# A state space stage written out without its loop, with SP's small transfers one or two a step

## Chip, cores, metric

One core of a Trainium2 chip runs the kernel. The metric is device time in microseconds for one execution, the median of several runs. The engines named below are TensorE (PE), VectorE (DVE), ScalarE (ACT), GpSimd (POOL) and SP, which here only issues DMAs.

## What is computed

An audio tower: three state space layers, each followed (but for the last) by a mean over pairs of positions, then attention, then a mixture of experts. Only the state space layers are touched. Cut to them:

```python
def _ssm_layer(x, A_log, Dp, W_dbc, W_dt, b_dt):      # x: (64, 750, 64), then 375, then 187 positions
    A = -jnp.exp(A_log)
    dbc = jnp.einsum('ble,ce->blc', x, W_dbc)
    delta, Bm, Cm = jnp.split(dbc, [DT_RANK, DT_RANK + N_STATE], axis=-1)   # 1, 64, 64
    delta = jax.nn.softplus(jnp.einsum('blr,er->ble', delta, W_dt) + b_dt)
    dA = jnp.exp(delta[..., None] * A)
    dBx = (delta * x)[..., None] * Bm[:, :, None, :]
    _, hs = jax.lax.associative_scan(combine, (dA, dBx), axis=1)   # h = dA * h + dBx along the positions
    y = jnp.einsum('blen,bln->ble', hs, Cm)
    return y + Dp * x
for i in range(3):
    x = _ssm_layer(x, A_log[i], D[i], W_dbc[i], W_dt[i], b_dt[i])
    if i < 2:
        b, l, d = x.shape
        x = x[:, :l // 2 * 2].reshape(b, l // 2, 2, d).mean(axis=2)
```

Attention over 187 positions and 16 experts with the two best taken follow, on the same 64 x 187 x 64 values.

## The kernel before

**Tiling.** The batch of 64 goes in 32 pairs. The 128 partitions hold 64 states by 2 members of the pair, and the positions lie along the free axis. A *scan step* treats one feature in layer 0 (750 columns), two in layer 1 (2 x 375) and four in layer 2 (4 x 187), so that every scan has 748 or 750 columns and a layer takes 64, 32 or 16 steps.

**Iterations.** One iteration runs layer 0 of pair i, layer 1 of pair i - 1 and layer 2 of pair i - 2: 112 steps, called step 0 to 111 here. There are 36 iterations, 0 to 35; the first and last few lack one or two of the layers. `everywhere` writes iterations 0 to 3 and 31 to 35 out one by one and runs 4 to 30 as a loop of the hardware (`Fori`) on every engine, with counts for the waits worked out in registers.

**One step.** TensorE spreads delta over the states (L831, `stack` by `pick` into `ps_d`, a ring of three), ScalarE makes the decay exp(delta A) in place (L607), GpSimd multiplies the input term by B in place (L737, L740, in `b_x`, a ring of four slots of two steps each), and VectorE scans (L700) into `h`. When 16 features are done (a group; four groups a layer), TensorE contracts the states with C, one segment of 64 positions at a time (L860, into `ps_y`), ScalarE copies it to `y_sb` (L625), and SP stores sets of up to six segments to `y_scratch` in DRAM (L459). The wanted diagonal of it is read again by `load_y` (L479, eight transfers a group: four quarters t by two members b) into `y_nat`.

**The chain.** Between the steps, one operation a step, run the small ones that prepare the operands of a coming layer (`CHAINS`): mean or transposition of x, delta by softplus, its split into three bfloat16 parts (`part`), `ustore` (SP, L431: delta x to `u_rows` in DRAM, from where `load_u`, L446, spreads it over the partitions as `b_x`), `stack` (SP, L418: the three parts to `stack`), and the products for B and C. `last`, `lastout` and `laststore` finish a pair (SP, L491 and L492: to `hidden`). A common counter, `chain_done`, orders them.

**Order.** `iteration_plan` writes one list for an iteration, and each engine runs its own part of it in order. For each step it lists: the load of `b_x` six steps ahead (every second step), GpSimd's product one step ahead, the spread, the segments due, rereads of y whose lag is over, and chain operations that are due (`DELAY`, `AFTER` give steps between them). A reread is listed `FETCH_LAG` steps after the group's last segment. What is left at the end of an iteration is put at the end of its list:

```python
            while to_fetch and to_fetch[0][0] <= 0:
                plan.append(to_fetch.pop(0)[1])
            for waiting in to_fetch:
                waiting[0] -= 1
...
    plan += [job for _, job in to_fetch]
```

SP issues all transfers of this stage from this one queue. `load_u` waits until the slot of the ring has been scanned (`scanned`); `store_set` waits for the copies and, for its first set, for the rereads of the group that used that half of `y_scratch` before (L458); `load_y` waits for the stores of its group. In step numbers, groups of layer 0 have their last segment at 28, 44, 60 and 70, of layer 1 at 78, 86, 94 and 99, of layer 2 at 103, 107, 111 and, in the next iteration, 3.

Of the kernel before, what the change touches and what calls it, by code (L numbers as in the profile page):

```python
# [18 lines left out]
GE = E // GROUPS  # L19
# [14 lines left out]
FETCH_LAG = (6, 6, 5)  # L34
# [15 lines left out]
def chain(k):  # L50
# [17 lines left out]
BY_DMA = ("stack", "ustore", "laststore")  # L68
CHAINS = {0: chain(0), 1: chain(1), 2: chain(2), "keep1": [("keep", 0)], "keep2": [("keep", 0)],
          "last": [("last", 0), ("lastout", 0), ("laststore", 0)]}  # L70
# [4 lines left out]
         "lastout": 1}  # L75
AFTER = {("low", "rest"): 3, ("low", "b"): 3, ("ustore", "stack"): 2, ("stack", "b"): 1, ("keep", "mean"): 3}
# [10 lines left out]
FIRST_FULL, LAST_FULL = 4, PAIRS - 1  # L87
# [132 lines left out]
def iteration_plan(i):  # L220
# [26 lines left out]
    for stage in range(LAYERS):  # L247
# [5 lines left out]
        for slot in range(STEPS[stage]):  # L253
# [31 lines left out]
def state_space_layers(nc, ctx, x, weights, u_rows, scratch, hidden):  # L285
# [68 lines left out]
    STACK_DMAS = 6  # L354
# [21 lines left out]
    def everywhere(eng, iteration):  # L376
# [11 lines left out]
    def _(sp):  # L388
# [8 lines left out]
        def load_x(pair, users=0):  # L397
            frm = [x[pair, b] for b in range(2)]

            if due(users):  # L400
                sp.wait_ge(chain_done, users)
            for b in range(2):
                sp.dma_start(x_nat[:, :, b, :], frm[b]).then_inc(x_loaded, 16)

        load_x(0)

        def stack_operands(i, kind):
# [54 lines left out]
        def load_y(i, stage, g):  # L462
# [5 lines left out]
            for n, count in zip(sets, in_dram):  # L468
                sp.wait_ge(stored[stage][n % 2], count)
            if g == 0:  # L470
                sp.wait_ge(chain_done, used)
            row = SEGS[stage] * CH * GE
            frm = scratch[stage][g % 2].rearrange("p c l e -> (p c l e)")
            for t in range(4):
                for b in range(2):
                    first = (32 * t + 16 * b) * row
                    diagonal = bass.AP(tensor=frm.tensor, offset=frm.offset + first,
                                       ap=[[row + GE, CH], [CH * GE, SEGS[stage]], [1, GE]])
                    sp.dma_start(y_nat[stage][CH * t:CH * t + CH, :, b, g * GE:(g + 1) * GE], diagonal)\  # L479
                      .then_inc(y_loaded[stage][g % 2], 16)  # L480

        def store_hidden(i):
# [3 lines left out]
            parts = [(to[b, 0:full * SEG, :].rearrange("(c q) e -> q c e", q=SEG), to[b, full * SEG:, :])  # L486
                     for b in range(2)]

            sp.wait_ge(chain_done, chained(i, "last", ("lastout", 0)))
            for b, (head, rest) in enumerate(parts):  # L490
                sp.dma_start(head, h_out[:, 0:full, 64 * b:64 * b + 64]).then_inc(h_stored, 16)  # L491
                sp.dma_start(rest, h_out[0:tail, full, 64 * b:64 * b + 64]).then_inc(h_stored, 16)  # L492

        store_u(-1, 0)
        stack_operands(-1, 0)

        def iteration(i):
            for what in iteration_plan(i):
# [4 lines left out]
                elif what[0] == "fetch":  # L503
                    load_y(i - what[2], what[1], what[3])
# [1354 lines left out]
```

## Time and profile before

| what | value |
|---|---|
| median of 3 runs | 9520.58 us (9520.3 to 9522.16) |
| profiled execution, its own time | 9520.55 us |
| its span, first to last instruction | 9518.7 us |
| VectorE busy | 7227.4 us (76%) |
| TensorE busy | 6790.7 us (71%) |
| GpSimd busy | 6176.8 us (65%) |
| ScalarE busy | 5479.8 us (58%) |
| TensorE's granted clock, mean | 0.740 |

Busy times are sums over the instructions of an engine. They are averages over three stages with different limits; the rows below are cut to the state space stage. In a timeline, the number in brackets is the time that the engine stood idle before the row, with what released it; "issue" means that it waited for nothing that the profile shows.

### The profile page before, as it was taken

The numbers are of one execution on the slowest core, as the hardware profiler recorded it, in microseconds if no ns is written. First come the engines' busy times: TensorE is split into PE (matmuls) and PEld (weight loads), VectorE is DVE, ScalarE is ACT, GpSimd is POOL, SyncE is SP. The second block draws the span as 40 slices with busy tenths as digits, with TensorE's granted clock in tenths as the row PEclk, the third lists the DMA queues.
The fourth block names the chain that finished last, engine by engine and source line by source line (L and its number), as shares of the span: only waits on it lengthen the run. The fifth ranks groups of instructions, "written<-read, shape, count | busy, mean of one in ns | idle before, by whom it ended". The sixth has DMA issues, their size and how long they took to land. (4 is left out here: it accounts for less than half of the span.)

```text
span 9518.7 us, 146253 instructions
## 1 busy us (share of the span) xinstructions
PE 6790.7 (71%) x43074; PEld 2754.0 (29%) x43074; DVE 7227.4 (76%) x7063; ACT 5479.8 (58%) x11302; POOL 6176.8 (65%) x4103
## 2 busy tenths in 40 slices
PE   5677767677767776776666777776776577777888
PEld 1222222222222222222222222222222345543333
DVE  6888888888888888888888888888887455555555
ACT  4566666666666666666666666666665344443333
POOL 4788877778877777777778787878886322220000
PEclk7777777777777777777777777778776555567988
DMA  5777777777777777777777777777776333330000
GB/s 168 235 263 250 254 253 243 254 253 252 254 248 251 250 249 252 251 250 251 243 248 253 250 247 253 255 245 257 254 254 213 92 94 93 93 93 14 8 7 7
DMA packets 984053, 1940.52 MB, mean 204 GB/s; under 512 B 588360, under 2 KB 671309, under 8 KB 983197
## 3 DMA queue, kind: packets, MB, share of 16 engines
q1 hardware_dynamic: 983197, 1930.48, 61.9%
q8 instruction: 370, 6.06, 0.3%
q14 instruction: 486, 3.98, 0.1%
HBM read 1459.34 MB, written 438.45 MB: 199 GB/s over the span
## 5 line engine op out<-in xcount | busy, mean ns | idle before, releaser
L700 DVE TENSOR_TENSOR_SCAN h<-ps_d,b_x 128x750 f32<-128x750 f32 (+1 forms) x3584 | 5910.1, 1702 | 1207.4 <-ACT ps_d L607 553.6
L607 ACT ACTIVATE ps_d<-ps_d,decay 128x750 f32<-128x750 f32 (+2 forms) x6144 | 3477.0, 620 | 2418.5 <-PE ps_d L831 2395.0
L737 POOL TENSOR_TENSOR b_x<-b_x,b_in 128x750 f32<-128x750 f32 x2048 | 3294.3, 1647 | 1026.2 <-DMA b_x<-u_rows 841.2
L831 PE MATMUL ps_d<-stack,pick 96*128 96x238 bf16 (+6 forms) x9728 | 2172.4, 337 | 1577.5 <-DVE h L700 1423.4
L740 POOL TENSOR_TENSOR b_x<-b_x,b_in 128x750 f32<-128x750 f32 (+1 forms) x1536 | 2473.8, 1641 | 609.2 <-DMA b_x<-u_rows 607.1
L860 PE MATMUL ps_y<-h,c_out 128*32 128x256 f32 x21504 | 2033.3, 467 | 568.2 <-DVE h L700 347.8
L831 PEld LDWEIGHTS ps_d<-stack,pick 96*128 96x128 bf16 x9728 | 746.9, 105 | 3257.7 <-DVE h L700 2340.6
L625 ACT ACTIVATE y_sb<-ps_y 128x512 f32<-128x512 f32 (+1 forms) x1408 | 825.2, 586 | 214.1 <-PE ps_y L860 205.5
L860 PEld LDWEIGHTS ps_y<-h,c_out 128*32 128x32 f32 x21504 | 507.0, 121 | 1429.4 <-issue 820.0
L1266 POOL TENSOR_TENSOR root<-root,power 96x2 f32<-96x2 f32 x128 | 89.3, 698 | 757.0 <-DVE root L993 757.0
L1607 DVE TENSOR_TENSOR weighted<-ps_m,active 128x375 f32<-128x375 f32 x512 | 258.1, 545 | 310.5 <-ACT active L1489 304.9
L1644 POOL TENSOR_TENSOR root_ffn<-root_ffn,power_ffn 125x3 f32<-125x3 f32 x32 | 27.2, 849 | 711.6 <-DVE root_ffn L993 711.6
L1173 ACT ACTIVATE probsT<-ps_t 96x384 f32<-96x384 f32 (+1 forms) x256 | 124.3, 485 | 416.5 <-PE ps_t L1342 416.5
L1489 ACT ACTIVATE active<-ps_h,b 128x375 f32<-128x375 f32 x512 | 261.5, 568 | 104.8 <-PE ps_h L1662 104.0
L1662 PE MATMUL ps_h<-xT_ffn,w 64*128 64x375 f32 x1024 | 263.5, 594 | 0.0
L779 PEld LDWEIGHTS ps_r<-halver,y_nat 64*128 64x128 f32 (+2 forms) x1152 | 222.2, 279 | 107.4 <-issue 67.7
L1669 PE MATMUL ps_m<-mix_parts,select 112*128 112x375 bf16 x512 | 161.1, 356 | 127.5 <-DVE weighted L1607 114.1
L1342 PE MATMUL ps_t<-ident_att,scores 96*96 96x96 f32 (+1 forms) x1024 | 211.8, 356 | 55.9 <-DVE scores L1242 51.3
L779 PE MATMUL ps_r<-halver,y_nat 64*128 64x32 f32 (+2 forms) x1152 | 246.0, 360 | 0.3
L1699 PE MATMUL ps_o<-weighted,w 128*64 128x375 f32 x1024 | 239.4, 549 | 0.6 <-DVE weighted L1607 0.6
L1275 POOL TENSOR_TENSOR rel_sc<-rel_sc,nothing 96x260 f32<-96x260 f32 (+3 forms) x256 | 230.8, 929 | 13.5 <-ACT rel_sc L1155 13.4
L1166 ACT ACTIVATE scores<-scores,top 96x187 f32<-96x187 f32 x512 | 224.9, 441 | 9.3 <-DVE top L1230 5.2
(158 smaller groups left out, 5626.0 us busy)
## 6 DMA issues: line engine op xcount, KB each, us to landing
b_x<-u_rows SPq DMA_DIRECT2D x1536, 750.0 KB, 5.7
y_scratch<-y_sb SPq DMA_DIRECT2D x384, 768.0 KB, 7.1
b_x<-u_rows SPq DMA_DIRECT2D x256, 748.0 KB, 5.8
spread<-rel_sc SPq DMA_DIRECT2D x128, 423.0 KB
y_scratch<-y_sb SPq DMA_DIRECT2D x128, 384.0 KB, 5.7
pos<-spread SPq DMA_DIRECT2D x128, 280.5 KB
stack<-part SPq DMA_DIRECT2D x192, 93.8 KB, 3.4
y_nat<-y_scratch SPq DMA_DIRECT2D x1024, 12.0 KB, 3.2
```

Of the source, the lines that this page charges most:

```text
L607: last = act.activation(d, d, ACT.Exp, scale=decay[:, stage, e:e + 1])
L625: act.activation(to, ps_y[:, 0:256 * segs], ACT.Copy).then_inc(y_copied, 1)
L700: dve.tensor_tensor_scan(h[:, g % 2, place * wide:(place + 1) * wide], ps_d[:, d_slot(stage, s), 0:wide], b_x[:, slot, half:half + wide], ...
L737: last = pool.tensor_tensor(b_u, b_u, b_in[0][:, 0:n], ALU.mult)
L740: last = pool.tensor_tensor(b_u, b_u, b_in[stage][:, None, 0:n].to_broadcast([128, f, n]), ALU.mult)
L779: last = pe.matmul(ps_r[:, a:a + rows // 2], y_nat[kind - 1][0:rows, c, :, :].rearrange("q b e -> q (b e)"), halver[0:rows, 0:rows // 2], ...
L831: last = pe.matmul(to[:, a:b], pick[:, r, :], stack[stage][:, q, a - j * n:b - j * n], start=True, stop=True)
L860: last = pe.matmul(to.rearrange("p (l e) -> p e l", e=GE), c_out[stage][:, piece, :, :].rearrange("p b l -> p (b l)"), states, start=True, ...
L1489: act.activation(active[:, p % 2, j, :], ps_h[:, p % 2, j, 0:tokens], ACT.Relu, bias=b1[:, e:e + 1]).then_inc(hidden_active, 1)
L1607: dve.tensor_tensor(weighted[:, p % 2, j, :], ps_m[:, j, 0:tokens], active[:, p % 2, j, :], ALU.mult)\
L1662: last = pe.matmul(ps_h[:, p % 2, j, 0:tokens], w1[rows, p, :], xT[rows, place, :], start=True, stop=True)
L1699: last = pe.matmul(ps_o[j * E:(j + 1) * E, 0:tokens], w2[:, 2 * p + j, :], weighted[:, p % 2, j, :], start=p == 0 and j == 1, stop=p == pa ...
```

## The change

The loop is gone: `everywhere` calls all 36 iterations one by one, on every engine, and the waits have constant counts. In SP's part of the plan:

- a reread of y is cut in four, two transfers a step (t = 0 to 3), each `FETCH_LAG` + t steps behind the last segment; the lags are 6, 5, 3, not 6, 6, 5;
- the stack copy of a part takes both members in one transfer, three transfers for six, and the three go one a step, beginning one step after `ustore`;
- the loads of the next pair's x go one a step behind the stack copies of layer 2's chain, not both behind its `ustore`;
- the stores of the result go in two steps, one for each member.

```diff
-FETCH_LAG = (6, 6, 5)
+FETCH_LAG = (6, 5, 3)
...
-    s += [("ustore", 0), ("stack", 0)]
+    s += [("ustore", 0)] + [("stack", p) for p in range(3)]
+    s += [("xload", b) for b in range(2)] if k == 2 else []
...
-BY_DMA = ("stack", "ustore", "laststore")
+BY_DMA = ("stack", "ustore", "xload", "laststore")
...
-          "last": [("last", 0), ("lastout", 0), ("laststore", 0)]}
+          "last": [("last", 0), ("lastout", 0), ("laststore", 0), ("laststore", 1)]}
...
-         "lastout": 1}
-AFTER = {("low", "rest"): 3, ("low", "b"): 3, ("ustore", "stack"): 2, ("stack", "b"): 1, ("keep", "mean"): 3}
+         "lastout": 1, "stack": 1, "xload": 1}
+AFTER = {("low", "rest"): 3, ("low", "b"): 3, ("stack", "b"): 0, ("xload", "b"): 0, ("laststore", "laststore"): 1, ("keep", "mean"): 3}
...
-                    to_fetch.append([FETCH_LAG[job[0]], ("fetch",) + job[:3]])
-            while to_fetch and to_fetch[0][0] <= 0:
-                plan.append(to_fetch.pop(0)[1])
-            for waiting in to_fetch:
-                waiting[0] -= 1
+                    to_fetch += [[FETCH_LAG[job[0]] + t, ("fetch",) + job[:3] + (t,)] for t in range(4)]
+            plan += [job for wait, job in to_fetch if wait <= 0]
+            to_fetch = [[wait - 1, job] for wait, job in to_fetch if wait > 0]
...
-    STACK_DMAS = 6
+    STACK_DMAS = 3
...
-        for i in range(FIRST_FULL):
-            iteration(i)
-        with eng.Fori(FIRST_FULL, LAST_FULL) as i:
-            iteration(i)
-        for i in range(LAST_FULL, ITERATIONS + 1):
+        for i in range(ITERATIONS + 1):
             iteration(i)
...
-            for p in range(3):
-                for b in range(2):
-                    row = 32 * p + 16 * b
-                    sp.dma_start(stack[kind][row:row + 16, :, :], part[64 * b:64 * b + 64, p, 0:n])\
-                      .then_inc(stacked, 16)
+            sp.dma_start(stack[kind][32 * p:32 * p + 32, :, :], part[:, p, 0:n]).then_inc(stacked, 16)
...
-            for n, count in zip(sets, in_dram):
-                sp.wait_ge(stored[stage][n % 2], count)
-            if g == 0:
+            if t == 0:
+                for n, count in zip(sets, in_dram):
+                    sp.wait_ge(stored[stage][n % 2], count)
+            if t == 0 and g == 0:
                 sp.wait_ge(chain_done, used)
...
-            for t in range(4):
-                for b in range(2):
...
+            for b in range(2):
...
-                    if what[1] == 2 and runs(i, 0):
-                        load_x(i + 1, chained(i, 2, ("delta", 0)))
+                elif what[0] == "chain" and what[2][0] == "xload":
+                    if runs(i, 0):
+                        load_x(i + 1, what[2][1], chained(i, 2, ("delta", 0)))
```

## Rows read from the trace of the kernel before

**Rows 1.** Table of stretches: busy us (x instructions), TensorE clock, DMA share, GB/s.
```profile
435.00:7369.00 6934.00, 4896.41 (x33274) 1809.50 (x33273) 5750.42 (x3889) 4415.78 (x8510) 5513.93 (x3467) 0.76 0.75 250
```

**Rows 2.** VectorE by line, 435 to 7369: busy us, mean ns, idle before, releasers.
```profile
L700 DVE TENSOR_TENSOR_SCAN h<-ps_d,b_x 128x750 f32<-128x750 f32 (+1 forms) x3405 | 5618.2, 1702 | 1132.7 <-ACT ps_d L607 538.0 <-POOL b_x L737 448.3 <-POOL b_x L740 132.3
```

**Rows 3.** Timeline of GpSimd, iteration markers (L721): start us, us.
```profile
652.81 0.49 POOL L721 TENSOR_TENSOR kept<-xT 128x187 f32<-128x187 f32 x1
...
876.56 0.49 POOL L721 TENSOR_TENSOR kept<-xT 128x187 f32<-128x187 f32 x1
...
4066.95 0.50 POOL L721 TENSOR_TENSOR kept<-xT 128x187 f32<-128x187 f32 x1
...
4295.47 0.50 POOL L721 TENSOR_TENSOR kept<-xT 128x187 f32<-128x187 f32 x1
```

**Rows 4.** Waits of VectorE and of SP, 4066.95 to 4295.47: total us, times, longest.
```profile
DVE h L700 <- ACT ps_d L607: 27.2, 19, 5.4
DVE h L700 <- POOL b_x L737: 12.7, 4, 5.4
DVE h L700 <- POOL b_x L740: 3.8, 3, 3.1
...
SPq L458 <- DMA y_nat<-y_scratch: 4.0, 1, 4.0
```

**Rows 5.** Timeline of VectorE, one iteration: start us, us, idle before in brackets.
```profile
4059.61 1.72 DVE L700 TENSOR_TENSOR_SCAN h<-ps_d,b_x 128x748 f32<-128x748 f32 x1 [1.06 <-ACT ps_d L607]
4066.77 9.77 DVE L700 TENSOR_TENSOR_SCAN h<-ps_d,b_x 128x750 f32<-128x750 f32 x6 [5.44 <-ACT ps_d L607]
4081.97 19.43 DVE L700 TENSOR_TENSOR_SCAN h<-ps_d,b_x 128x750 f32<-128x750 f32 x12 [5.43 <-POOL b_x L737]
...
4182.46 3.33 DVE L700 TENSOR_TENSOR_SCAN h<-ps_d,b_x 128x750 f32<-128x750 f32 x2 [4.50 <-POOL b_x L737]
4188.32 3.33 DVE L700 TENSOR_TENSOR_SCAN h<-ps_d,b_x 128x750 f32<-128x750 f32 x2 [2.53 <-POOL b_x L737]
...
4282.14 4.93 DVE L700 TENSOR_TENSOR_SCAN h<-ps_d,b_x 128x748 f32<-128x748 f32 x3 [3.14 <-POOL b_x L740]
```

**Rows 6.** Timeline of SP, same iteration: DMA issues merged (x many), start us, us.
```profile
4064.53 7.86 SPq L479 DMA_DIRECT2D y_nat<-y_scratch  x16
4075.34 2.40 SPq L446 DMA_DIRECT2D b_x<-u_rows  x2
...
4165.22 3.85 SPq L479 DMA_DIRECT2D y_nat<-y_scratch  x8
4169.24 1.21 SPq L431 DMA_DIRECT2D u_rows<-t_decay  x2
...
4266.00 4.59 SPq L479 DMA_DIRECT2D y_nat<-y_scratch  x8
4270.76 3.97 SPq L418 DMA_DIRECT2D stack<-part  x6
```

**Rows 7.** DMA issues, 2000 to 6500: xcount, KB each, median us to landing.
```profile
b_x<-u_rows SPq DMA_DIRECT2D x951, 750.0 KB, 5.7
y_scratch<-y_sb SPq DMA_DIRECT2D x236, 768.0 KB, 7.1
...
y_scratch<-y_sb SPq DMA_DIRECT2D x78, 384.0 KB, 5.7
```

**Rows 8.** Timeline of TensorE, first spread of an iteration.
```profile
4063.41 1.43 PE L831 MATMUL ps_d<-stack,pick 96*128 96x512 bf16 x4 [4.59 <-issue]
```

**Rows 9.** Timelines of VectorE and SP, passage from iteration 30 to 31.
```profile
7023.63 1.72 DVE L700 TENSOR_TENSOR_SCAN h<-ps_d,b_x 128x748 f32<-128x748 f32 x1 [1.06 <-ACT ps_d L607]
...
7042.47 9.77 DVE L700 TENSOR_TENSOR_SCAN h<-ps_d,b_x 128x750 f32<-128x750 f32 x6 [5.91 <-POOL b_x L737]
...
7035.41 1.17 SPq L446 DMA_DIRECT2D b_x<-u_rows  x2
```

**Rows 10.** One line, L459 (stores to y_scratch), 2000 to 6500 us.
```profile
DMA to landing us min/median/max: 2.5/6.9/9.7
```

More of the change, by code:

```diff
@@ L395, in _, with load_x, stack_operands @@
             sp.dma_start(dst, src).then_inc(consts_in, 16)
-        def load_x(pair, users=0):
-            frm = [x[pair, b] for b in range(2)]
+        def load_x(pair, b, users=0):
             if due(users):
                 sp.wait_ge(chain_done, users)
-            for b in range(2):
-                sp.dma_start(x_nat[:, :, b, :], frm[b]).then_inc(x_loaded, 16)
-        load_x(0)
-        def stack_operands(i, kind):
+            sp.dma_start(x_nat[:, :, b, :], x[pair, b]).then_inc(x_loaded, 16)
+        for b in range(2):
+            load_x(0, b)
+        def stack_operands(i, kind, p):
             parts = fixed(sp, chained(i, kind, ("reset", 0) if kind else ("low", 1)))
@@ L460, in store_set, with load_y @@
               .then_inc(stored[stage][n % 2], 16)
-        def load_y(i, stage, g):
+        def load_y(i, stage, g, t):
             sets = [(g * SETS[stage] + w) for w in range(SETS[stage])]
@@ L473, in load_y, with store_hidden @@
             frm = scratch[stage][g % 2].rearrange("p c l e -> (p c l e)")
-            for t in range(4):
[L475 to L482, printed above, removed]
+            for b in range(2):
+                first = (32 * t + 16 * b) * row
+                diagonal = bass.AP(tensor=frm.tensor, offset=frm.offset + first,
+                                   ap=[[row + GE, CH], [CH * GE, SEGS[stage]], [1, GE]])
+                sp.dma_start(y_nat[stage][CH * t:CH * t + CH, :, b, g * GE:(g + 1) * GE], diagonal)\
+                  .then_inc(y_loaded[stage][g % 2], 16)
+        def store_hidden(i, b):
             full = LENGTHS[2] // SEG
@@ L485, in store_hidden @@
             to = hidden[i - 3]
-            parts = [(to[b, 0:full * SEG, :].rearrange("(c q) e -> q c e", q=SEG), to[b, full * SEG:, :])
-                     for b in range(2)]
+            head, rest = to[b, 0:full * SEG, :].rearrange("(c q) e -> q c e", q=SEG), to[b, full * SEG:, :]
             sp.wait_ge(chain_done, chained(i, "last", ("lastout", 0)))
-            for b, (head, rest) in enumerate(parts):
-                sp.dma_start(head, h_out[:, 0:full, 64 * b:64 * b + 64]).then_inc(h_stored, 16)
-                sp.dma_start(rest, h_out[0:tail, full, 64 * b:64 * b + 64]).then_inc(h_stored, 16)
+            sp.dma_start(head, h_out[:, 0:full, 64 * b:64 * b + 64]).then_inc(h_stored, 16)
+            sp.dma_start(rest, h_out[0:tail, full, 64 * b:64 * b + 64]).then_inc(h_stored, 16)
         store_u(-1, 0)
-        stack_operands(-1, 0)
+        for p in range(3):
+            stack_operands(-1, 0, p)
         def iteration(i):
@@ L503, in iteration @@
                 elif what[0] == "fetch":
-                    load_y(i - what[2], what[1], what[3])
+                    load_y(i - what[2], what[1], what[3], what[4])
                 elif what[0] == "load":
@@ L636, in iteration @@
                     chain_step(i, what[1], what[2])
-        everywhere(act, iteration)
+        everywhere(iteration)
     @block.vector
@@ L708, in iteration @@
                     chain_step(i, what[1], what[2])
-        everywhere(dve, iteration)
+        everywhere(iteration)
     @block.gpsimd
@@ L748, in iteration @@
                     chain_step(i, what[1], what[2])
-        everywhere(pool, iteration)
+        everywhere(iteration)
     @block.tensor
@@ L874, in iteration @@
                     chain_step(i, what[1], what[2])
-        everywhere(pe, iteration)
+        everywhere(iteration)
 TOKENS = LENGTHS[2]
```

12 lines of the change are left out of this document (6 added, 6 removed).

## The prediction

> **What bounds the kernel now.** I began with the table of stretches [rows 1]: from 435 to 7369 us, 73% of the span, the kernel is in the state space stage, and VectorE is the busiest engine, 5750 of 6934 us. Behind it (attention and experts) no line of the change runs; the 435 us ahead hold start-up and short iterations. Next, the groups by line over the same stretch [rows 2]: nearly all of VectorE's work is the scan at L700, and it sat idle 1132.7 us before scans, 538.0 for ScalarE's decay (L607) and 580.6 for GpSimd's product (L737, L740). That idle time is what the change can win.
>
> Iterations are marked by GpSimd's L721 on 187 columns; in the loop two markers lie 228.5 us apart [rows 3]. In that iteration VectorE waits 27.2 us for ScalarE and 16.5 for GpSimd [rows 4]. Scans back to back have a pitch of 1.61 us (six run from 4066.77 to 4076.54, [rows 5]).
>
> The timeline of VectorE over that iteration [rows 5] shows where: 5.44 us at its start, 5.43 six scans later, 4.50 and 2.53 in its middle, 3.14 near its end; the rest is crumbs for ScalarE. SP's timeline [rows 6] explains all but the first. SP takes its queue in order. A load of b_x may go once its slot of the ring is scanned free, and its unit is needed six scans (9.7 us) later; it takes 0.6 us to issue (1.17 for two, [rows 9]), 5.7 to land [rows 7] and some 1.6 in GpSimd, so about 1.8 us of lateness are free. One burst of eight y_nat rereads (3.9 us, 0.48 each) fits between two loads 3.2 us apart; two together don't. In the middle y_nat x8, u_rows x2, two x loads and stack x6 stand in the queue with one load among them, and VectorE loses 7.0. Near the end it is y_nat x8 and stack x6 back to back, 8.6 us, which cost 3.1. At the end of the plan all that is left over is flushed at once, y_nat x16 in 7.86 us, and the next load goes at 4075.34.
>
> The first stall is another thing: TensorE stood 4.59 us for nothing that the trace shows ("issue") ahead of the iteration's first spread [rows 8], and SP stands 2.95 us between that burst and its load. These are the loop's back edges.
>
> **Straight-line code in the same trace.** Iterations 0 to 3 and 31 on are outside the loop. Entering iteration 31, VectorE goes from its last stage 2 scan (7023.63) to the scan behind the burst (7042.47) in 18.84 us [rows 9]; in the loop it takes 22.36 (4059.61 to 4081.97). Seven pitches are 11.27, so the passage loses 7.6 us and 11.1. Its load goes 10.2 us after the last scan could end (7025.24) against 14.1 in the loop: in both, the loss is that lateness less some 2.6 to 3.0. Iteration 3, straight too, took 223.75 us against 228.5 [rows 3]. So the edge's 5.4 us are worth only 3.5 on VectorE, because the burst behind it then is waited for longer.
>
> **The change, part by part.**
>
> 1. *The loop goes.* Register arithmetic ahead of waits goes with it; iteration 3, which has none, differs by no more than the edge, so I count that at nothing (it lies beside SP's long waits for scans). The edge gives 3.5 us an iteration; bounds 0 and 5.4.
>
> 2. *The flush at the end.* With lag 3 + t in stage 2, the last two quarters of group 1 and all four of group 2 are still left over: 12 transfers for 16. Group 2's must wait for its own store, issued just ahead, and that store waits for the rereads of group 0 (4.0 us a time, [rows 4]). These now go in quarters behind steps 106 to 109 instead of at once behind 108, so they land about 2.5 us earlier, and the store with them. Three pairs of rereads (2.9 us) hide part of its landing (5.7, [rows 7]), some 2 us are waited, and 8 transfers take 3.8. In sum the load goes about 9 us late, VectorE loses 6.4 for 11.1, and the gain with the edge is 4.7 an iteration. Bounds: 1 (the store lands in 9.7, [rows 10], not 5.7) and 7 (nothing waited for the store).
>
> 3. *The middle.* Eight rereads go two a step (0.95 us), then u_rows (1.2), stack copies one a step, x loads one a step. A stack copy now has twice the bytes and rows; no row shows its issue. From below 0.66 (a half-size one, 3.97 / 6, [rows 6]), from above 1.3 (two of them); I take 0.8, nearer the lower end, since a b_x load of 750 KB goes in 0.6. The fullest pair of steps holds a load, four rereads and two stack copies: 0.6 + 1.9 + 1.6 = 4.1 us in 3.2, so a load goes 1 to 2 us late, within what is free. Of 7.0 us I count 6.4 as won; bounds 3 and 7. The chain of stage 2 behind them ends three steps later (step 60, not 57); its first user, stage 1's first product, is fed at step 63: nothing, and 1.6 us for each step by which that is wrong.
>
> 4. *Near the end.* Steps 98 to 101 hold two loads, u_rows, a store, three stack copies and six rereads, some 8 us in 6.4: a load about 2 us late. Of 3.1 us I count 2.4 won; bounds 0 and 3.1.
>
> 5. *Hidden stores in two steps; rereads of stage 1 five steps behind their store.* Five steps are 8.05 us and the store lands in 7.1 [rows 7]: nothing, or under 1 us of SP's time ahead of a load that may be 1.8 late.
>
> Lost cover: TensorE and ScalarE catch up during these stalls, and 27.2 us an iteration already end in ScalarE's decay. I take 1 us more, bounds 0 and 6.
>
> Sum: 4.7 + 6.4 + 2.4 - 1.0 = 12.5 us by the loop's 27 iterations = 338, and about 7 us in each of four full straight ones, 28: 366 us. The profiled execution took 9520.55 (span 9518.7 and 1.9 around it) and the median of the runs is 9520.58, so they are one number. 9520.6 - 366 = 9154; I say 9150.
>
> Of the back edge the row shows 4.59 us of TensorE [rows 8]. The Trainium skill, Advanced Engine Details and Errata, Control Flow Timing, puts a branch at 0.05 to 0.11 us: by it part 1 would be worth 27 x 0.1 = 3 us, an estimate, and the sum would give some 9245. The Trainium skill, Runtime: NRT & Kernel Launch, Instruction fetch mechanics, says that a taken branch to code that isn't in the fetched pages stalls the engine until it is fetched; the trace agrees with this one, by the 4.59 us and by the straight passage without such a gap.
>
> **Rivals.**
>
> *Half comes back as other waits.* For: ScalarE's share of the idle time is already the larger one, and work that caught up in a stall loses its cover. Against: TensorE and ScalarE mostly wait for VectorE here, not it for them. With 6 us an iteration: 9520 - 6 x 27 - 15 = 9343. Chance 0.20.
>
> *The edge isn't the loop's.* What stalls TensorE in the first step is something else, and stays. Against it [rows 9]. 9150 + 3.5 x 27 = 9245. Chance 0.05. The Trainium skill's Control Flow Timing (Advanced Engine Details and Errata) would have it so.
>
> *More comes back.* If every wait for GpSimd and the edge went, 16.5 + 5.4 = 22 us by 27 = 594: 8926. The flush speaks against. Below 9040: 0.08.
>
> *Slower: SP stands for a store that hasn't landed.* Rereads now follow stores by 3 and 5 steps (4.8 and 8.05 us), and SP's queue is in order, so the b_x loads stand behind that wait. With each store at the longest landing, 9.7 us [rows 10], four groups of stage 2 cost 4.9 each and four of stage 1 1.6: 26 us an iteration, against 13.5 won: 9520 + 27 x 12.5 = 9858. It decides from 13.5 us an iteration on. Against: by the medians it is 0.9 us in stage 2 and nothing in stage 1, and 1.8 are free each time. Chance 0.04; that it only cancels the gain, *no difference*, 0.02.
>
> The forecast itself, 9040 to 9240, has 0.61. The range for 8 in 10 takes in the half-back case and leaves most of the others out: 9020 to 9350. Faster 0.94, same 0.02, slower 0.04, by 0.2% (19 us), about what this kernel's measurement can tell from no change.
>
> **What would show it.** TensorE's gap of 4.6 us ahead of the first spread gone, and none like it elsewhere. Markers about 216 us apart. The stalls of 4.5, 2.5 and 3.1 us gone or under 1; one of 5 to 7 us left behind the flush, with 12 rereads in it and a short wait of SP for y_scratch. Waits for GpSimd 16.5 to about 8 us an iteration, for ScalarE 27 to about 23. I am wrong if SP waits over 2 us at each group's reread, if waits for L607 rise over 30 us, or if a stack copy takes over 1.3 us to issue.

## The result, and the profile after

| | before | after |
|---|---|---|
| median | 9521.37 us (9520.3 to 9531.64, 4 runs) | 9158.78 us (9131.94 to 9167.46, 4 runs) |
| profiled execution | 9520.55 us | 9156.03 us |
| its span | 9518.7 us | 9154.0 us |
| instructions | 146253 | 129302 |

The ratio of the medians is 0.9612, with a 95% interval of 0.9591 to 0.9633: 363 us less. The forecast was 9150, a gain of 366, with a range of 9020 to 9350.

The stretch of the state space stage now ends at 7011 us and not at 7369 [rows 1], so the gain lies there. The table of stretches, with columns as in [rows 1], and the scan's group in the same stretch, as in [rows 2]:

```profile
435.00:7011.00 6576.00, 4897.78 (x33273) 1772.12 (x33273) 5744.02 (x3889) 4415.97 (x8509) 5511.17 (x3466) 0.77 0.80 263
```

```profile
L690 DVE TENSOR_TENSOR_SCAN h<-ps_d,b_x 128x750 f32<-128x750 f32 (+1 forms) x3405 | 5613.6, 1702 | 781.1 <-ACT ps_d L597 357.7 <-POOL b_x L727 256.2 <-POOL b_x L730 111.5
```

VectorE's work is the same to 6 us of 5750, and TensorE's clock 0.77 for 0.76. What went is idle time before scans: 781.1 us for 1132.7 [rows 2]. Waits for ScalarE's decay fell from 538.0 to 357.7, for GpSimd's products from 580.6 to 367.7; the remaining 55.7 us of the 781.1 have smaller releasers, 41.2 of them "issue". Those are taken for waits for GpSimd here, by one of them: GpSimd's three products from 4434.29 on take 1.6 us each, and the scan that the profile lets wait for nothing starts at 4436.02, behind the first.

```profile
4434.29 4.84 POOL L730 TENSOR_TENSOR b_x<-b_x,b_in 128x750 f32<-128x750 f32 x3 [1.49 <-DMA b_x<-u_rows]
```

One iteration in the middle, beside [rows 3, 4]. First the markers in GpSimd's timeline, then VectorE's waits between them (total us, times, longest).

```profile
4320.31 0.49 POOL L711 TENSOR_TENSOR kept<-xT 128x187 f32<-128x187 f32 x1
...
4535.25 0.49 POOL L711 TENSOR_TENSOR kept<-xT 128x187 f32<-128x187 f32 x1
```

```profile
DVE h L690 <- POOL b_x L727: 10.8, 6, 4.8
DVE h L690 <- ACT ps_d L597: 8.2, 10, 1.8
DVE h L690 <- POOL b_x L730: 5.5, 7, 1.7
DVE h L690 <- issue: 1.3, 1, 1.3
```

The markers lie 214.9 us apart, 228.5 before [rows 3]; over the stretch this distance runs from 211 to 222. Waits for GpSimd are 17.6 us with the one of "issue" (16.5 before), for ScalarE 8.2. The 27.2 of before [rows 4] has one wait too many: VectorE's busy 189.8 us in that window and the waits of 43.7 sum to 233.5 in 228.5, since a stall of 5.4 lies on each border of it; the next iteration of the same trace has 21.1, and the one ahead of this one in the changed kernel 12.2. So 21 or 22 became 8 to 12, where the edge's 5.4 are part of the 21. Over the whole run ScalarE's share fell from 553.6 to 374.6 us.

The single iteration is no average one: it shows nothing won of the waits for GpSimd. So here are the means of VectorE's waits before scans over 27 iterations, from the third marker on, by their place behind the iteration's marker ("issue" counted with GpSimd). The mean distance of the markers is 227.9 us before and 215.3 after, 12.6 less.

| place | GpSimd, before | after | ScalarE, before | after |
|---|---|---|---|---|
| 4 to 28 us, behind the flush | 6.3 | 4.4 | 0 | 0 |
| 28 to 88 us | 0.2 | 0.3 | 6.2 | 3.7 |
| 88 to 125 us, the middle | 7.3 | 4.5 | 0 | 0.4 |
| 125 us to 25 us ahead of the next marker | 0.7 | 1.5 | 7.7 | 7.3 |
| 25 to 9 us ahead of it, near the end | 3.7 | 1.6 | 0.4 | 0.3 |
| 9 us ahead to 4 us behind it, the edge | 1.7 | 1.7 | 4.4 | 0.4 |
| all | 19.9 | 14.0 | 18.6 | 12.0 |

VectorE's timeline shows what is left of the five stalls in [rows 5], and SP's shows why, beside [rows 6]:

```profile
4330.73 19.43 DVE L690 TENSOR_TENSOR_SCAN h<-ps_d,b_x 128x750 f32<-128x750 f32 x12 [4.84 <-POOL b_x L727]
...
4425.38 3.33 DVE L690 TENSOR_TENSOR_SCAN h<-ps_d,b_x 128x750 f32<-128x750 f32 x2 [0.90 <-POOL b_x L727]
4431.36 3.33 DVE L690 TENSOR_TENSOR_SCAN h<-ps_d,b_x 128x750 f32<-128x750 f32 x2 [2.65 <-POOL b_x L727]
4436.02 4.94 DVE L690 TENSOR_TENSOR_SCAN h<-ps_d,b_x 128x750 f32<-128x750 f32 x3 [1.33 <-issue]
...
4518.50 3.32 DVE L690 TENSOR_TENSOR_SCAN h<-ps_d,b_x 128x748 f32<-128x748 f32 x2 [0.70 <-POOL b_x L730]
4522.29 3.32 DVE L690 TENSOR_TENSOR_SCAN h<-ps_d,b_x 128x748 f32<-128x748 f32 x2 [0.47 <-POOL b_x L730]
4526.09 3.32 DVE L690 TENSOR_TENSOR_SCAN h<-ps_d,b_x 128x748 f32<-128x748 f32 x2 [0.47 <-POOL b_x L730]
...
4544.94 17.82 DVE L690 TENSOR_TENSOR_SCAN h<-ps_d,b_x 128x750 f32<-128x750 f32 x11 [4.11 <-POOL b_x L727]
```

```profile
4418.98 0.55 SPq L408 DMA_DIRECT2D stack<-part  x1
4419.59 0.87 SPq L395 DMA_DIRECT2D t_delta<-in_x_dram  x1
4420.50 4.57 SPq L435 DMA_DIRECT2D b_x<-u_rows  x1
4425.11 0.81 SPq L395 DMA_DIRECT2D t_delta<-in_x_dram  x1
```

```profile
4531.12 6.70 SPq L468 DMA_DIRECT2D y_nat<-y_scratch  x14
4537.87 1.18 SPq L435 DMA_DIRECT2D b_x<-u_rows  x2
4539.14 0.54 SPq L448 DMA_DIRECT2D y_scratch<-y_sb  x1
4539.72 1.65 SPq L435 DMA_DIRECT2D b_x<-u_rows  x2
4546.28 1.71 SPq L468 DMA_DIRECT2D y_nat<-y_scratch  x4
```

*Start.* The 5.44 us are gone. Behind the flush one stall is left: 4.84 at 4330.73, 4.11 at 4544.94. In the queue, the flush stands as 14 rereads in 6.70 us (12 left over and two of group 1 on time), and the next load goes at 4537.87. The last stage 2 scan started at about 4527.7, the second of the pair at 4526.09; it could end 8.6 us before that load. From its start to the scan behind the stall are 17.2 us for seven pitches of 11.27, so 6.0 us are lost here, of 11.1 before.

*Middle.* Before, stalls of 4.50 and 2.53; now 0.90, 2.65 and 1.33, together 4.9 us. The stack copies went out of the way (0.55 to 0.61 us each), and so did the rereads. The loads of x (L395, which the profile names `t_delta`) did not: behind the first one, a b_x load takes 4.57 us to issue.

*Near the end.* Before 3.14; now three crumbs, 0.70, 0.47 and 0.47.

SP does not wait for a store inside the flush: 14 rereads in 6.70 us are 0.48 each, and group 2's store, issued just ahead, landed in 2.9. The wait comes after it. The next store, of the group that ends at step 3, goes at 4539.14 and lands in 7.1 us; its rereads come three steps behind, and SP stands from 4541.4 to 4546.3 for it. Each iteration has one such wait 4 to 16 us behind the marker, 4.5 to 6.6 us in full iterations, 155 us in all.

Two rows on the terms that were bounded and not seen before: the issue of a stack copy (L408: duration ns, least, median and largest), and SP's waits for stores to land in the stretch.

```profile
L408 SPq DMA_DIRECT2D stack<-part x186: 547/589/1280, 2040.4 to 6438.4; - x186
```

```profile
SPq L468 <- DMA y_scratch<-y_sb: 216.7, 97, 6.6
```

### The profile page after: what moved, and what is told of

Its sections match the earlier page's. It is cut to its first block and busy times, and to the rows that moved or that the text cites. A ratio compares the mean times of both kernels' runs of the same rounds, so it can differ in the third digit from the quotient of the medians.

```text
span 9154.0 us, 129302 instructions
## 1 busy us (share of the span) xinstructions
PE 6795.5 (74%) x43074; PEld 2728.4 (30%) x43074; DVE 7222.4 (79%) x7063; ACT 5481.0 (60%) x11302; POOL 6174.1 (67%) x4103
## 5 line engine op out<-in xcount | busy, mean ns | idle before, releaser
L690 DVE TENSOR_TENSOR_SCAN h<-ps_d,b_x 128x750 f32<-128x750 f32 (+1 forms) x3584 | 5905.7, 1702 | 853.0 <-ACT ps_d L597 374.6
L1634 POOL TENSOR_TENSOR root_ffn<-root_ffn,power_ffn 125x3 f32<-125x3 f32 x32 | 27.2, 849 | 708.6 <-DVE root_ffn L983 708.6
L1265 POOL TENSOR_TENSOR rel_sc<-rel_sc,nothing 96x260 f32<-96x260 f32 (+3 forms) x256 | 230.8, 929 | 13.5 <-ACT rel_sc L1145 13.4
L769 PEld LDWEIGHTS ps_r<-halver,y_nat 64*128 64x128 f32 (+2 forms) x1152 | 190.6, 243 | 92.5 <-issue 61.9
L769 PE MATMUL ps_r<-halver,y_nat 64*128 64x32 f32 (+2 forms) x1152 | 213.2, 327 | 0.3
```

The costliest lines, as they stand in the source:

```text
L690: dve.tensor_tensor_scan(h[:, g % 2, place * wide:(place + 1) * wide], ps_d[:, d_slot(stage, s), 0:wide], b_x[:, slot, half:half + wide], ...
L769: last = pe.matmul(ps_r[:, a:a + rows // 2], y_nat[kind - 1][0:rows, c, :, :].rearrange("q b e -> q (b e)"), halver[0:rows, 0:rows // 2], ...
```

## The experiments

Each ran beside the kernel before on the same chip, in three rounds; its ratio is to that kernel. Differences are between medians in us. Each ratio is known to 15 to 22 us, and the kernel before had medians from 9521 to 9534 in the five sets of runs, so below some 25 us two kernels are not told apart. Expectations are quoted as they stood before each run.

### The loop alone, the order alone

The first kernel is the one before with `everywhere` calling all iterations one by one; the second is the changed one with the loop put back.

```diff
# e1: the kernel before, loop out          # e2: the changed kernel, loop in
-        for i in range(FIRST_FULL):       +        for i in range(FIRST_FULL):
-            iteration(i)                  +            iteration(i)
-        with eng.Fori(...) as i:          +        with eng.Fori(FIRST_FULL, LAST_FULL) as i:
-            iteration(i)                  +            iteration(i)
-        for i in range(LAST_FULL, ...):   +        for i in range(LAST_FULL, ITERATIONS + 1):
+        for i in range(ITERATIONS + 1):   -        for i in range(ITERATIONS + 1):
             iteration(i)                               iteration(i)
```

> The loop goes, SP's order stays as it was. Theory (the edge gives 3.5 us of VectorE an iteration, by the straight passages of the trace): 9521 - 3.5 x 27 = 9426, 9400 to 9450; TensorE's 4.6 us gap is gone, the stalls of 4.5, 2.5 and 3.1 us stay, the one behind the flush grows from 5.4 to about 6. Rival (most of the 362 us won come from the loop: register arithmetic and fetches all along it): below 9300. Rival (the edge is hidden): 9500 and up.

> The new order of SP's transfers, the loop kept. Theory: the order is worth about 10 us an iteration in the middle and near the end, and the loop's edge keeps its 3.5 to 5.4: 9159 + 95 = 9254, 9230 to 9300. If the two parts overlap (the flush hides the edge when it ends earlier or later), the two gains don't add up to 362. Rival (the loop made most of it): above 9400.

Measured: 9422.6 us (0.9895, 0.9878 to 0.9911) for the loop alone, 9238.4 (0.9699, 0.9683 to 0.9715) for the order alone. So taking out the loop is worth 103 us in the old order, 3.8 for each of its 27 iterations, and 80 in the new one, 3.0; the order is worth 287 us with the loop kept and 264 with the loop gone. Both times are as expected. TensorE's waits for "issue" ahead of a spread, over the whole run, in the kernel before, in the changed one, in the loop alone and in the order alone:

```profile
PE ps_d L831 <- issue: 142.9, 29, 6.3
```

```profile
PE ps_d L821 <- issue: 3.4, 1, 3.4
```

```profile
PE ps_d L827 <- issue: 12.0, 3, 5.6
```

```profile
PE ps_d L826 <- issue: 133.0, 26, 6.4
```

About one gap an iteration where there is a loop, next to none where there isn't. The gap of 4.6 us [rows 8] is the loop's. That it gives 3.0 to 3.8 and not 5 has another reason than the forecast's, that the burst behind it is waited for longer. In the old order, with the loop alone gone, the waits 4 to 28 us behind the marker are 5.8 us in the mean of 27 iterations, and 6.3 before. What stands in the edge's place is a wait of about 1.4 us for GpSimd ahead of the iteration's scans, and ScalarE's waits from 125 us to near the end grew from 7.7 to 9.5. One passage of that kernel:

```profile
4457.45 6.55 DVE L696 TENSOR_TENSOR_SCAN h<-ps_d,b_x 128x750 f32<-128x750 f32 x4 [1.36 <-POOL b_x L733]
...
4474.30 19.43 DVE L696 TENSOR_TENSOR_SCAN h<-ps_d,b_x 128x750 f32<-128x750 f32 x12 [6.73 <-POOL b_x L733]
```

### The rereads: whole or in quarters, and their lags

The changed kernel with all eight transfers of a group in one step again and the lags of before; and the quarters with stage 1 and 2 at lags 6 and 4 for 5 and 3.

```diff
-FETCH_LAG = (6, 5, 3)
+FETCH_LAG = (6, 6, 5)    # e5; e7: (6, 6, 4), in quarters
...
-                    to_fetch += [[FETCH_LAG[job[0]] + t, ("fetch",) + job[:3] + (t,)] for t in range(4)]
+                    to_fetch += [[FETCH_LAG[job[0]], ("fetch",) + job[:3] + (t,)] for t in range(4)]
```

> The changed kernel, with a group's eight rereads together again, at the old lags (6, 6, 5); stack copies and loads of x stay spread. Of the 264 us between the unrolled old order (9423) and the changed kernel (9159) this tells the share of the rereads. Theory (bursts of eight fit between two b_x loads unless a second burst follows; the flush is 16 again and near the end three bursts stand close): 3 us an iteration behind the flush, 1 to 2 near the end, 9159 + 4.5 x 31 = 9300, 9260 to 9340. Rival (stack copies and x made the gain): 9159 to 9190.

> The changed kernel, each reread of stages 1 and 2 one step later (lags 6, 6, 4 for 6, 5, 3). SP's waits for y_scratch to land (L468, 226 us in all) should fall to under 100. Theory (those waits are mostly free, and the flush grows from 12 to 14 transfers behind a later store): 9159 + 1.5 x 31 = 9205, 9160 to 9220. Rival (SP's waits for stores are what the b_x loads lose now): 9060 to 9130.

Measured: 9267.7 us (0.9726, 0.971 to 0.9742), 109 more than the changed kernel, for the whole rereads; 9292.4 (0.9762, 0.9746 to 0.9779), 134 more, for quarters with the longer lags, where 9205 was expected and 9220 was the upper bound. So quarters with these lags are no better than whole rereads. The second is the telling one: in quarters, a step or two of lag are dear. SP's waits over the whole run, of that kernel:

```profile
SPq L447 <- DMA y_nat<-y_scratch: 114.3, 37, 4.4
```

SP stood 114.3 us at a store, waiting for the rereads of the group that used that half of `y_scratch` before; in the changed kernel it was 29.6, and 97.2 with whole rereads at the long lags, so this wait goes with the lags. The flush is longer too, 14 rereads for 12, and the stall behind it 6.01 us at 4393.61. So quarters need the shorter lags. Whether whole rereads at the shorter lags would do as well wasn't run: how much of the 109 us is the quarters' own stays open.

### The flush carried into the next iteration

Rereads left over at an iteration's end keep their lags, in the next plan, two a step, and aren't flushed. Once with the lags 6, 5, 3 and once with 6, 6, 4.

```diff
-    plan, to_fetch, todo, begin = [], [], [], 0
+    plan, todo, begin = [], [], 0
+    to_fetch = carried(i)      # the rereads of pair i - 3 whose lag ends after step 111
...
-    plan += [job for _, job in to_fetch]
```

> The changed kernel; rereads that are left at the end of an iteration are not flushed there but keep their steps, 112 to 117, in the next one. Theory (the 4 to 5 us stall seven scans into each iteration is SP behind the flush of 12 rereads and one store that has to land): VectorE wins 4 to 5 us an iteration, 9159 - 4.5 x 31 = 9020, 8990 to 9050. Rival (that stall is the ring of b_x or GpSimd behind ScalarE's last copy of the chain, and only moves): 9130 to 9159.

> The kernel that carries the left-over rereads into the next iteration (9083), with the same later lags (6, 6, 4). No flush is there to grow, so only the waits for stores are left of the difference. Theory (they cost one or two us an iteration near the end of stage 2): 9083 - 1.5 x 31 = 9036, 9010 to 9083. Rival (they are free): 9083 within 15.

Measured: 9082.7 us (0.9536, 0.9518 to 0.9554) and 9120.7 (0.958, 0.9562 to 0.9598). Both expectations fell: the first lies above its 9050, and the second was to be faster than the first, or the same. The stall behind the flush is gone: VectorE's timeline at the start of an iteration has 17 scans in a row where a stall of 4 to 5 us stood.

```profile
4497.63 27.93 DVE L700 TENSOR_TENSOR_SCAN h<-ps_d,b_x 128x750 f32<-128x750 f32 x17 [0.25 <-POOL b_x L737]
```

```profile
SPq L478 <- DMA y_scratch<-y_sb: 71.5, 66, 3.8
```

```profile
DVE h L700 <- ACT ps_d L607: 432.2, 456, 4.4
...
DVE h L700 <- POOL b_x L737: 187.8, 118, 19.5
...
DVE h L700 <- POOL b_x L740: 107.2, 102, 9.2
```

In the mean of 27 iterations the waits 4 to 28 us behind the marker fell from 4.4 us to 0.3, which over the 30 full iterations would be some 120; the kernel gave 76. Waits for GpSimd over the whole run fell by 127 us (422.2 to 295.0, the 41 of "issue" as before), those for ScalarE rose by 58 (374.6 to 432.2). So the rival that half comes back is real in this kernel: of the 58 us, some 27 stand in the same 24 us, 1.0 an iteration for none. SP's wait for y_scratch is down from 226.5 us in the whole run to 71.5: the 155 that went are the waits behind the flush, for the store that the flush had held up. With the longer lags, SP stands 222.3 us at stores for the rereads ahead of them and 17.6 at rereads for stores; it is the slower by 38.

### The stack copies and the loads of x

Three kernels put the middle back by degrees: six stack copies in three steps (e10); six copies in one step, x still apart (e11); copies, x loads and the stores of the result all together as before, beside the quarters and new lags (e6). A fourth leaves the order and cuts the bytes of the x loads (e12): it leaves out all but 16 of the 750 pieces of every later load, so its later pairs are computed from old x.

```diff
-    STACK_DMAS = 3
+    STACK_DMAS = 6                                             # e10, e11, e6
...
-AFTER = {..., ("stack", "b"): 0, ("xload", "b"): 0, ...}
+AFTER = {..., ("ustore", "stack"): 2, ("stack", "b"): 1, ...}   # e11, e6; and "stack" out of DELAY
...
-            sp.dma_start(x_nat[:, :, b, :], x[pair, b]).then_inc(x_loaded, 16)
+            sp.dma_start(x_nat[0:16, 0, b, :], x[pair, b][0:16, 0]).then_inc(x_loaded, 16)   # e12, pair > 0
```

> The changed kernel, each part's stack copy in two transfers again, one part a step as in the change. Tells the share of the merge. Theory (a merged copy takes 0.59 us to issue, as a half-size one does, so the merge saves three issues of 0.65 in each of three clusters that stand near the limit): 3 to 4 us of SP an iteration, of which half reaches VectorE: 9159 + 1.8 x 31 = 9215, 9170 to 9240. Rival (free): 9159 within 15.

> The changed kernel, six stack copies together two steps behind the u_rows store, as before, but the loads of x one a step behind them and the result stored in two steps, as in the change. Against the kernel with both together (9413) it tells the share of x and the result stores. Theory (most of the 254 us is the stack burst on top of rereads in quarters): 9300 to 9400. Rival (x right behind u_rows holds the next b_x load up for 3 us where the stack burst follows): 9200 to 9260.

> The changed kernel, with six stack copies together two steps behind the u_rows store, both loads of x right behind that store, and the result stored in one step, as before; rereads stay in quarters. Theory: the six copies are 3.9 us of queue in one place, less harm than with a burst of rereads beside them: 2 to 4 us an iteration, 9159 + 3 x 31 = 9252, 9210 to 9290. If the parts add up, its loss and that of the kernel with whole rereads make 264 us. Rival (rereads alone matter): 9159 to 9190.

> The changed kernel, but after the first pair a load of x brings only 16 of its 750 pieces of 256 bytes (the transfer is left out but for a stub, so later pairs compute on what was there). Tells what x does to the middle stall, of which 4.9 us an iteration (0.9 + 2.65 + 1.33) are left, and which the split into 112 and 13 rows didn't cut although the next b_x load then issued in 0.6 us. Theory (the bytes of x delay the landing of the b_x loads beside them, wherever they are issued): the 2.65 goes, 9159 - 3.5 x 30 = 9054, 9020 to 9100. Rival (the stack copies and rereads around it hold it, x is innocent): 9159 within 20.

Measured: 9243.7 us (0.9691, 0.9669 to 0.9713) with six copies apart, 85 more than the changed kernel; 9358.8 (0.9811, 0.9785 to 0.9837) with the six together, 115 more again; 9412.8 (0.9878, 0.9861 to 0.9895) with all of it together, 54 more again and 254 in all. The merge, three DMAs for six, was to give 56 us and at most 81, and gave no less than that. But 9412.8 is far above the 9290 expected at most, and the parts were to make 264 us together. 254 for this part with 109 for the rereads is more than the 264 that the whole order gives. In the old stack order the quarters and lags are worth the 10 us between 9422.6 (the loop alone) and 9412.8, no difference that these runs tell. The parts don't add up. The small transfers share one queue, and a burst left in it seems to keep most of the stalls.

With little x: 9110.1 us (0.9549, 0.953 to 0.9569), 49 less, where 105 was expected. Its timelines of SP and VectorE in the middle:

```profile
4163.92 0.69 SPq L398 DMA_DIRECT2D t_delta<-in_x_dram  x1
4164.65 0.57 SPq L438 DMA_DIRECT2D b_x<-u_rows  x1
```

```profile
4174.76 6.55 DVE L693 TENSOR_TENSOR_SCAN h<-ps_d,b_x 128x750 f32<-128x750 f32 x4 [1.27 <-POOL b_x L730]
```

The b_x load behind x goes in 0.57 us for 4.57, and the middle loses 1.27 us for 4.9. In the mean of 27 iterations the middle's waits for GpSimd fell from 4.5 to 0.8 us, and its waits for ScalarE rose from 0.4 to 2.1. Over the whole run those for GpSimd fell by 113 us ("issue" counted with them) and those for ScalarE rose from 374.6 to 442.1: less than half arrived.

### x in rows that divide

The x load goes to 125 partitions. Cut in 112 and 13:

```diff
-            sp.dma_start(x_nat[:, :, b, :], x[pair, b]).then_inc(x_loaded, 16)
+            for q0, q1 in ((0, 112), (112, 125)):
+                sp.dma_start(x_nat[q0:q1, :, b, :], x[pair, b][q0:q1]).then_inc(x_loaded, 16)
```

> The changed kernel; each load of x (125 partitions) goes as one of 112 and one of 13 partitions. Theory (a load of x on 125 partitions clogs the queue, so that the next b_x load takes 2.8 to 5.3 us to issue and VectorE loses 3 to 4 us in the middle): that issue falls under 1 us, 2 to 3 us an iteration are won, 9159 - 2.5 x 30 = 9084, 9060 to 9110. Rival (the bytes or their 256-byte pieces hold it up, not the row count): issue stays above 2.5 us and the time within 15 us of 9159. Rival (two more issues cost more than they free): above 9170.

Measured: 9165.4 us (0.9623, 0.9607 to 0.9639): no difference, where 75 us less was expected. The issue was cured and the time wasn't. The b_x load behind x took 0.72 us to issue, and still a product in GpSimd waited for such a load. First the 13 us around the x loads by the table of stretches, in the changed kernel and in this one, and then this one's issue and GpSimd's wait:

```profile
4419.00:4432.00 13.00, 5.38 (x35) 1.48 (x31) 9.45 (x7) 7.33 (x12) 8.22 (x6) 0.73 0.78 242
```

```profile
4415.00:4428.00 13.00, 6.40 (x45) 1.75 (x41) 10.47 (x8) 8.38 (x14) 7.95 (x6) 0.79 0.95 318
```

```profile
4417.90 0.72 SPq L436 DMA_DIRECT2D b_x<-u_rows  x1
```

```profile
4425.99 3.23 POOL L728 TENSOR_TENSOR b_x<-b_x,b_in 128x750 f32<-128x750 f32 x2 [3.03 <-DMA b_x<-u_rows]
```

In the changed kernel the DMA engines were 0.78 busy and moved 242 GB/s; here 0.95 and 318. The b_x loads of these stretches took 8.6 and 8.3 us from issue to landing at the median, where 5.7 is that of all. So the x loads seem to cost twice, once as a held-up queue and once as the share of the DMA engines they take. But the cure did reach VectorE: in the mean of 27 iterations the middle's waits for GpSimd fell from 4.5 to 2.5 us. ScalarE's there rose from 0.4 to 1.9, and over the whole run GpSimd's fell by 62 us while ScalarE's rose by 71. So the time is unchanged mostly because the waits changed hands, and the premise of the expectation for little x, that this cut left the middle's stall alone, doesn't hold. The Trainium skill, DMA: Bandwidth & Descriptors, Why a DMA increments its semaphore by 16 and not by 1, says under "How many engines (k)" that a DMA is spread over the largest number of engines up to 16 that divides its outer dimensions. By that rule it would be 5 for 125 rows, 16 for 112 and 13 for 13, an estimate. The trace agrees as far as the DMA share goes, 0.78 for 0.95; which engines took x isn't seen in it.

### TensorE given more to do

On the carried version: where a step has no other work for TensorE, the spread is computed twice. VectorE, GpSimd and SP get no instruction more.

```diff
-        def spread_delta(i, stage, s):
+        def spread_delta(i, stage, s, again):
...
+            for _ in range(again):
+                spread(ps_d[:, d_slot(stage, s), :], stage, s)
             spread(ps_d[:, d_slot(stage, s), :], stage, s).then_inc(d_ready, 1)
...
+                    # again is 1 where none of TensorE's other work follows before the next spread
```

> The kernel that carries left-over rereads (9083); in the 25 of 112 steps where TensorE has neither a segment nor a chain product, it spreads delta twice (the first result is written over). VectorE waits 432 us for ScalarE there, and the same steps cost 0.8 us where TensorE's granted clock is at its upper level and 3.9 us at the lower one. Theory (those waits are TensorE at its lower clock after idle steps): the mean granted clock rises and waits for ScalarE fall by 100 to 250 us, 8830 to 8990. Rival (the clock falls for other reasons, the doubled spreads only lengthen the way to the decay): 9083 to 9200, waits for ScalarE above 432.

Measured: 9008.2 us (0.944, 0.9416 to 0.9465), 74 less than the carried version and the fastest of all. The direction was expected, the channel not. Over the whole run the mean granted clock rose from 0.749 to 0.771, but waits for ScalarE's decay didn't fall (432.2 and 455.6); those for GpSimd did, from 295.0 to 204.3, most of it in one line, L738, 112.8 for 187.8:

```profile
DVE h L701 <- ACT ps_d L608: 455.6, 471, 12.5
...
DVE h L701 <- POOL b_x L738: 112.8, 62, 19.6
```

The expected 8830 to 8990 was missed. Why more work on TensorE shortens waits for GpSimd stays open; no run here varied TensorE's work alone at a fixed clock.

## Why the prediction was right, and where it wasn't

**The sum was right, two of its terms weren't, and their errors cancelled.** 12.5 us an iteration were forecast, and the markers lie 12.6 us closer in the mean of 27 iterations. The terms of the queue hold 5.8 + 2.8 + 2.1 = 10.7 of it in that mean, where 13.5 was forecast; waits elsewhere gave about 2 more, where 1.0 was to be lost. That the two errors meet at 366 for 363 us is luck. In the single iteration of the rows it is 13.6, with 5.1 + 2.2 + 1.5 = 8.8 in the queue's terms.

*The loop's edge, 3.5 us:* right in size. 3.0 to 3.8 by the two kernels with one part each, and TensorE's gap gone. The rival that the edge isn't the loop's is out, and with it the Trainium skill's branch price (Advanced Engine Details and Errata, Control Flow Timing) as a measure of what a loop costs: by it the loop would be worth 3 us in all, an estimate, and it was worth 80 to 103. The rule that fits the gap is that of the Trainium skill, Runtime: NRT & Kernel Launch, Instruction fetch mechanics, that a taken branch to code not yet fetched stalls the engine. The traces agree, by 29 gaps in the kernel before and 3 with only its loop taken out. None of them shows the fetch itself, and no run parts it from the loop's register arithmetic, which went with the loop.

*Flush and edge together, 4.7 us:* a little small. 5.1 measured in the rows and 5.8 in the mean: VectorE loses 6.0 us for 11.1 (6.4 was forecast), the load goes 8.6 late (9), the flush holds 12 rereads. The "some 2 us" of waiting for group 2's store inside it weren't there; SP's wait for a store comes behind the flush, 4.5 to 6.6 us, and it doesn't hold VectorE up, which runs 12 scans in a row from 4330.73 on. It is the largest stall left, and carrying the flush over takes it away.

*The middle, 6.4 of 7.0 us:* mis-sized. 2.2 were won by the rows of one iteration, 7.03 to 4.9, and 2.8 in the mean, both below the lower bound of 3. The step that failed was "the fullest pair of steps holds a load, four rereads and two stack copies: 0.6 + 1.9 + 1.6 = 4.1 us in 3.2": it sized the steps with the stack copies and left out those with the x loads. There a b_x load takes 4.57 us to issue and 8.6 to land. The runs show x as the cause: with few of its bytes, the middle loses 1.27, and 0.8 to GpSimd in the mean. The stack copy, bounded by 0.66 and 1.3 and taken as 0.8, goes in 0.59 at twice the size, so its error went the other way and was small.

*Near the end, 2.4 of 3.1 us:* close. 2.1 in the mean, and 1.5 in the rows, 3.14 to three crumbs of 1.64; within its bounds.

*Lost cover, 1.0 us the other way:* wrong in sign for the change as a whole, and this is what filled the hole. ScalarE's waits were to lose some cover and grow; they fell by 179 us over the whole run, from 553.6 to 374.6. Half of that is the edge's, counted already: the trace of the kernel before puts the stall at the edge down to ScalarE in 17 of 26 passages, 89 us together, and to GpSimd in nine, 44. Without it ScalarE's waits fell by 90 us. With the loop alone gone they were 494.6, which without the edge's is 30 more, so there the forecast's lost cover came, 1.1 us an iteration; the order then took off 120. So the order's 264 us are some 150 of waits for GpSimd (608.7 to 422.2, with those named "issue", 5.2 and 41.2) and 120 for ScalarE. In the means, most of ScalarE's fall from before to after lies 28 to 88 us behind the marker, 6.2 to 3.7 us. The forecast had counted one wait of 5.4 twice in its 27.2 us an iteration (above), and its "ScalarE's share of the idle time is already the larger one" is wrong by its own [rows 2]: 538.0 us for ScalarE and 580.6 for GpSimd. In the kernels that smoothed the queue further they grew again, in the carried one (+58), with little x (+67) and with x cut in two (+71), and a part of it at the very place where a stall had gone. So no rule "fewer stalls, less cover" comes out of these runs, nor its opposite; the section below shows what one such wait depends on.

*The waits forecast for the signature.* "Waits for GpSimd 16.5 to about 8" was wrong, "for ScalarE 27 to about 23" too; the base of 43.7 was 5 too high by the wait counted twice, so 38.7 (228.5 less the 189.8 busy) to 25.8 was measured. In the mean of 27 iterations GpSimd's went from 19.9 to 14.0 and ScalarE's from 18.6 to 12.0. *Markers 216 us apart:* 214.9.

*The hidden stores and rereads of stage 1, nothing:* they weren't timed by themselves; the 54 us between e11 and e6 are x loads and these stores together.

**The rivals.** That half comes back elsewhere (9343) isn't what happened here; about half did with the flush carried over and with little x. That SP stands for a store that hasn't landed (9858): the waits are there, 97 in the stretch, 216.7 us and up to 6.6 us each, but all of them together are less than the gain. 155 us of them are one reread in each iteration, behind the flush, so "over 2 us at each group's reread", the forecast's sign of being wrong, is met by one group of the twelve. That more comes back (8926) would have wanted the flush gone; the carried kernel and the one with more for TensorE reach 9083 and 9008.

## What to carry to other kernels

Cost each step of an in-order DMA queue with every transfer that it holds, the rare ones above all: here the x loads issued in 0.8 to 0.9 us, and the next issue and the landings around them paid. A loop's back edge is to be priced by the gap ahead of the first instruction behind it, less what then waits longer elsewhere. When several bursts feed the same queue, each may bring back much of the loss by itself, so parts measured one by one don't sum. One iteration's waits are no mean: take them over all iterations. And a sum that comes out right isn't evidence for its terms, which want a row each.

## What the runs showed that wasn't expected

**The same steps of TensorE held VectorE up where the granted clock was low.** The steps in which TensorE does the last products and the mean of a pair are the same in the changed kernel and in the carried one. In the first TensorE was granted 0.97 of full speed (2.4 GHz) there, in the second 0.50 (1.2 GHz). The table of stretches, VectorE's timeline and TensorE's, first of the changed kernel, then of the carried one:

```profile
4380.00:4390.00 10.00, 9.27 (x83) 3.89 (x78) 9.10 (x7) 6.84 (x11) 9.62 (x7) 0.97 0.70 182
```

```profile
4384.57 21.21 DVE L690 TENSOR_TENSOR_SCAN h<-ps_d,b_x 128x750 f32<-128x750 f32 x13 [0.82 <-POOL b_x L727]
```

```profile
4383.08 0.49 PE L821 MATMUL ps_d<-stack,pick 96*128 96x512 bf16 x2
4383.50 0.64 PE L850 MATMUL ps_y<-h,c_out 128*32 128x256 f32 x8
4384.07 0.85 PE L769 MATMUL ps_r<-halver,y_nat 64*128 64x32 f32 x6
```

```profile
4549.00:4559.00 10.00, 9.96 (x50) 4.34 (x46) 6.02 (x5) 4.33 (x7) 10.00 (x7) 0.50 0.59 173
```

```profile
4555.36 1.72 DVE L700 TENSOR_TENSOR_SCAN h<-ps_d,b_x 128x750 f32<-128x750 f32 x1 [2.48 <-ACT ps_d L607]
4558.52 3.47 DVE L700 TENSOR_TENSOR_SCAN h<-ps_d,b_x 128x750 f32<-128x750 f32 x2 [1.44 <-ACT ps_d L607]
```

```profile
4553.55 0.81 PE L831 MATMUL ps_d<-stack,pick 96*128 96x512 bf16 x2
4554.29 1.08 PE L860 MATMUL ps_y<-h,c_out 128*32 128x256 f32 x8
4555.30 1.48 PE L779 MATMUL ps_r<-halver,y_nat 64*128 64x32 f32 x6
```

The next spread starts at 4384.85 in the one and at 4556.71 in the other. So spread, segment and mean take a step of 0.42 + 0.57 + 0.78 = 1.77 us at the one level, close to VectorE's pitch of 1.61, and 0.74 + 1.01 + 1.41 = 3.16 at the other. VectorE's scans then start 3.16 us apart (4555.36 and 4558.52), and it waits 2.48 and 1.44 us for a decay that waits for TensorE; in the changed kernel 13 scans run in a row there. In the stretch at the low level TensorE was busy for 9.96 of 10 us. So a saving elsewhere that moves these steps into a slow phase can show up as waits for ScalarE. Over 27 iterations, from 28 to 88 us behind the marker, where these steps lie, the waits for ScalarE are 6.2 us in the kernel before, 3.7 in the changed one and 4.4 in the carried one, at mean granted clocks of 0.78, 0.82 and 0.78. That is some 68 us of the fall in the changed kernel, and only 18 of the 58 that came back in the carried one. Why the granted clock there differs between the kernels no run shows.

**A DMA's issue didn't follow its size.** A stack copy of twice the bytes took as long to issue (0.589 us at the median) as one of half of them (0.594 in the kernel before), and merging three pairs was worth 85 us. That is not told apart from the 49 that nearly all bytes of the x loads were worth.
